# Shorter runs of context products, and two small attention steps on GpSimd, in an eight-core cross-attention layer

**Trace summary.** How to read it: one execution, slowest core, us unless ns; L and a number is a source line. 1 busy time by engine, 2 the same in 40 slices (tenths; PEclk the granted TensorE clock), 3 DMA queues, 4 the chain that set the end, 5 groups by cost and what they waited for, 6 DMA issues and landing times.

```text
span 335.8 us, 6048 instructions; the slowest of 8 cores (332.1 to 335.8 us)
## 1 busy us (share of the span) xinstructions
PE 311.4 (93%) x2404; PEld 234.0 (70%) x2404; DVE 214.5 (64%) x287; ACT 193.2 (58%) x368; POOL 126.9 (38%) x92
## 2 busy tenths in 40 slices
PE   3799989999979999999999999999999999899995
PEld 3789979999979986666566555655555655566674
DVE  2479891433839997775867868868867964620053
ACT  3375762442821147775766766867847857955620
POOL 2000520110500114466365365554545744725510
PEclk9899979999999999999999999999999999999999
DMA  6997979995083000791981962954985807925833
GB/s 168 250 331 227 247 219 235 268 268 153 0 210 76 0 2 0 133 208 34 187 187 31 174 169 47 191 136 85 166 245 98 156 0 135 203 104 100 152 128 125
DMA packets 22636, 49.08 MB, mean 146 GB/s; under 512 B 2768, under 2 KB 12496, under 8 KB 22608
## 3 DMA queue, kind: packets, MB, share of 16 engines
q1 hardware_dynamic: 18000, 31.92, 34.6%
q0 software_dynamic: 4608, 16.78, 26.8%
HBM read 23.82 MB, written 3.15 MB: 80 GB/s over the span
## 4 chain that ended last, share of the span: by engine, by line
PE 70%; DVE 12%; DMA 9%; ACT 3%; POOL 2%; issue 1%; SPq 1%; ACTq 0%; POOLq 0%
PE bank L956 14%; PE first L929 13%; PE bank L942 13%; PE first L989 7%; DVE part_max L703 6%; PE bank L970 5%; DMA wq_raw<-in_wq 5%; PE bank L851 4%; PE bank L841 4%; PE first L851 3%; PE bank L853 2%; POOL chunk L426 2%; DMA k_stack<-keys 2%; PE first L841 2%; DMA ctx_raw<-in_ctxT 2%; DVE attn_parts L742 2%
## 5 line engine op out<-in xcount | busy, mean ns | idle before, releaser
L584 ACT ACTIVATE probs<-bank 128x512 f32<-128x512 f32 (+1 forms) x208 | 113.3, 597 | 40.3 <-PE bank L942 37.6
L703 DVE TENSOR_REDUCE part_max<-first 128x1 f32<-128x804 f32 x128 | 121.7, 981 | 22.9 <-PE first L929 21.7
L929 PE MATMUL first<-k_stack,q_stack 96*128 96x402 f32 x256 | 69.2, 359 | 9.7 <-DVE part_max L703 7.2
L942 PE MATMUL bank<-q_stack,k_stack 128*128 128x512 f32 (+1 forms) x208 | 74.9, 418 | 1.4 <-ACT probs L584 1.4
L452 POOL TENSOR_TENSOR run_sum<-probs 128x1024 f32<-128x1024 f32 x24 | 58.8, 2448 | 42.7 <-ACT probs L584 24.1
L929 PEld LDWEIGHTS first<-k_stack,q_stack 96*128 96x128 f32 x256 | 44.1, 189 | 27.1 <-DVE part_max L703 16.2
L942 PEld LDWEIGHTS bank<-q_stack,k_stack 128*128 128x128 f32 (+1 forms) x208 | 37.0, 185 | 20.9 <-issue 10.3
L956 PE MATMUL bank<-probs,values 128*32 128x256 f32 (+1 forms) x832 | 51.5, 383 | 0.0
L450 POOL DMA_DIRECT2D run_sum<-probs x32 | 27.8, 870 | 46.3 <-DMA run_sum<-probs 24.0
L956 PEld LDWEIGHTS bank<-probs,values 128*32 128x32 f32 (+1 forms) x832 | 23.7, 109 | 22.2 <-ACT probs L584 8.1
L811 PE MATMUL first<-x_parts,chunk 128*128 128x256 f32 x192 | 28.6, 311 | 7.6 <-ACT chunk L472 5.1
(11 more groups left out here) (83 smaller groups left out, 335.5 us busy)
## 6 DMA issues: line engine op xcount, KB each, us to landing
run_sum<-probs POOLq DMA_DIRECT2D x32, 512.0 KB, 5.4
k_stack<-keys SPq DMA_DIRECT2D x24, 201.0 KB, 4.1
wq_raw<-in_wq SPq DMA_DIRECT2D x7, 512.0 KB, 9.3
ctx_raw<-in_ctxT SPq DMA_DIRECT2D x16, 192.0 KB, 6.7
q_stack<-q_scr SPq DMA_DIRECT2D x24, 128.0 KB, 3.5
wo_raw<-in_wo SPq DMA_DIRECT2D x5, 512.0 KB, 5.4
wq_raw<-in_wkv SPq DMA_DIRECT2D x8, 256.0 KB, 4.0
ctx_raw<-in_ctxT SPq DMA_DIRECT2D x16, 128.0 KB, 4.0
```

The lines of the kernel that those rows point to most:

```text
L584: nc.scalar.activation(probs[0:rows, t, h * BANK:(h + 1) * BANK], second[j % NSB][0:rows, :], ACT.Exp, scale=SCALE).then_inc(exp_done, 1)
L703: nc.vector.tensor_reduce(part_max[:, u, half:half + 1], first[:, 2 * half:2 * half + 2, 0:CH], AX.XY, ALU.max).then_inc(first_read, 1)
L929: last = nc.tensor.matmul(first[:, c, 0:CH], q_stack[n % NS][0:S3, u * P:(u + 1) * P], k_stack[n % NS][0:S3, c * CH:(c + 1) * CH], start=T ...
L942: nc.tensor.matmul(second[j % NSB][0:rows_of(kt), :], k_stack[n % NS][:, kt * P:kt * P + rows_of(kt)], q_stack[n % NS][:, h * BANK:(h + 1) ...
```

**Timings so far.**

| what | whole span |
|---|---|
| span of the 8 cores | 332.1 to 335.8 us |
| busy TensorE / VectorE / ScalarE / GpSimd | 93% / 64% / 58% / 38% |
| chain that ended last: TensorE / VectorE / DMA / ScalarE / GpSimd | 70% / 12% / 9% / 3% / 2% |
| idle time of VectorE ahead of its maxima (L703), mostly waiting for the first scores | 22.9 us |
| idle time of ScalarE ahead of its exponentials (L584), mostly waiting for the second scores | 40.3 us |
| granted TensorE clock from slice 8 on, in tenths | 9 or more |

**Task.**

```python
def _lora_linear(x, W, A, B):
    return x @ W + SCALING * (x @ A @ B)
...
q = _lora_linear(hidden_states, Wq, Aq, Bq).reshape(bsz, q_len, NH, HD)
k = _lora_linear(traces, Wk, Ak, Bk).reshape(bsz, t_len, NKV, HD)
v = _lora_linear(traces, Wv, Av, Bv).reshape(bsz, t_len, NKV, HD)
...
scores = jnp.einsum('bhqd,bhtd->bhqt', q, k) / jnp.sqrt(jnp.asarray(HD, q.dtype))
attn = jax.nn.softmax(scores, axis=-1)
context = jnp.einsum('bhqt,bhtd->bhqd', attn, v)
...
out = _lora_linear(context, Wo, Ao, Bo)
return hidden_states + out
```

**Modification.** The batches of a head become five, and the last of them moves from slot 2 to slot 3 of the next head; none has more than four tiles or blocks. The copy, the reciprocals and the high part move with it by one slot. Division and low part of heads 0 to 6 are written into GpSimd's list, behind the adds of tiles 5 and 9; those of the last head stay on VectorE. The three slots with a second pair of first scores become 1, 6 and 11.

```diff
-EXTRA_PAIRS = (3, 6, 9)
+EXTRA_PAIRS = (1, 6, 11)
...
-CONTEXTS = {5: (0, 1, 2, 3), 8: (4, 5, 6), 11: (7, 8, 9), NT + 2: (10, 11, 12)}
-BLOCKS = {8: ((None, 0),), NT + 2: ((0, None), (1, None), (None, 12), (2, None))}
+CONTEXTS = {5: (0, 1, 2), 8: (3, 4, 5, 6), 10: (7, 8), NT: (9, 10, 11), NT + 3: (12,)}
+BLOCKS = {10: ((None, 0),), NT: ((0, None),), NT + 3: ((None, 12), (1, None), (2, None))}
...
-COPY_SLOT = 2
-RECIP_SLOTS = (3, 4, 5)
-DIVIDE_SLOT = 7
-HIGH_SLOT = 8
-LOW_SLOT = 11
+COPY_SLOT = 3
+RECIP_SLOTS = (4, 5, 6)
+DIVIDE_BEHIND, LOW_BEHIND = 5, 9
+HIGH_SLOT = 9
...
+            def divide(n):
+                pool.wait_ge(recip_done, (n + 1) * len(RECIP_SLOTS))
+                nc.gpsimd.tensor_tensor(attn[:, :], context[:, 0, :], recip, ALU.mult).then_inc(attn_done, 1)
+
+            def attn_low(n):
+                pool.wait_ge(attn_hi, n + 1)
+                nc.gpsimd.tensor_tensor(attn_parts[:, n, 1, :], attn[:, :], attn_parts[:, n, 0, :].bitcast(F32),
+                                        ALU.subtract).then_inc(attn_lo, 1)
+
             for n in range(NKV):
                 for i, (j, tile) in enumerate(ADD_ORDER):
                     add_tile(n, j, tile)
                     if (n, i) == (0, 1):
                         add_values(NT - 1)
+                    if n >= 1 and tile == DIVIDE_BEHIND:
+                        divide(n - 1)
+                    if n >= 1 and tile == LOW_BEHIND:
+                        attn_low(n - 1)
...
-                    if n >= 1 and t == DIVIDE_SLOT:
-                        divide(n - 1)
-                    if n >= 1 and t == LOW_SLOT:
-                        attn_low(n - 1)
...
-            for t in CONTEXTS[NT + 2]:
+            batch(NKV - 1, NT)
+            for t in CONTEXTS[NT + 3]:
                 context_tile(NKV - 1, t)
-            for which in BLOCKS[NT + 2][:-1]:
+            for which in BLOCKS[NT + 3][:-1]:
                 denominators(NKV - 1, which)
             for u in range(UN):
                 o_product(u, O_TILES)
-            denominators(NKV - 1, BLOCKS[NT + 2][-1])
+            denominators(NKV - 1, BLOCKS[NT + 3][-1])
```

More of the change, by code:

```diff
@@ L734, in take_reciprocals, with divide_last, attn_low_last @@
                     nc.vector.transpose(recip, columns.unsqueeze(2).broadcast_to([P, QN // HD, HD])).then_inc(recip_done, 1)
-            def divide(n):
-                dve.wait_ge(recip_done, (n + 1) * len(RECIP_SLOTS))
+            def divide_last():
+                dve.wait_ge(recip_done, NKV * len(RECIP_SLOTS))
                 nc.vector.tensor_tensor(attn[:, :], context[:, 0, :], recip, ALU.mult).then_inc(attn_done, 1)
-            def attn_low(n):
-                dve.wait_ge(attn_hi, n + 1)
-                nc.vector.tensor_tensor(attn_parts[:, n, 1, :], attn[:, :], attn_parts[:, n, 0, :].bitcast(F32),
+            def attn_low_last():
+                dve.wait_ge(attn_hi, NKV)
+                nc.vector.tensor_tensor(attn_parts[:, NKV - 1, 1, :], attn[:, :], attn_parts[:, NKV - 1, 0, :].bitcast(F32),
                                         ALU.subtract).then_inc(attn_lo, 1)
@@ L797, in _ @@
                 take_reciprocals(NKV - 1, i)
-            divide(NKV - 1)
-            attn_low(NKV - 1)
+            divide_last()
+            attn_low_last()
             low_xa(1, oa_bank)
```

**Forecast.** TensorE and VectorE were taken to pace each other in attention; 1.6 us saved less 0.3 us refill gave 1.3 us for each of five heads, 6.5 us, so 337.0 became about 331 us, range 326.5 to 335.5.

**After the run.** The kernel needs nearly the same time, 0.47% less.

The change makes the kernel a little faster: the ratio to before is 0.9953, with a 95% interval of 0.993 to 0.9975. That is 0.47%, about 1.6 us of some 338 us, where 6 us were forecast. The ratio goes by the runs in which no die was slowed; the medians of all 20 runs each, 337.08 us after and 339.16 us before, lie 2.1 us apart. The profiled execution after took 337.05 us, with a span of 334.9 us on its slowest core. From slice 13 on, and so in all heads, the granted clock is 9 tenths or more in both profiles; slice 12 of each shows 7.

What follows compares the result with a forecast made beforehand.

Steps and rivals of the forecast that it cites:

- the forecast's sum: Attention heads: 1.6 us saved less 0.3 us for a refill, 1.3 us for each of five heads, 6.5 us.
- The forecast's own way to no gain: Attention: copy in slot 3 still holds up VectorE's maxima, leaving only the fifth batch's refill, 0.3 us over seven heads: 339 us.
- half of the 3.2 us: Steady attention head: of about 3.2 us waiting and refills around batches, 1.6 us would be saved.
- One more batch: Attention head: the refill of one more batch on TensorE would cost 0.3 us.
- a long batch by itself makes TensorE wait: Last batch of a head, 3.2 us without scores: VectorE and ScalarE run out of work, then TensorE waits for a maximum.
- The low part on VectorE: Attention: 1727 ns on average for 256 columns on VectorE, each time making the maxima behind it late; it goes.
- The last two heads give nothing: End of attention: the last two heads have few maxima left, so no saving was counted there.

**Why the prediction was wrong.**

**The direction and the engine moves were right; the size was off by a factor of four.** The gain came from the low part (the subtraction in `attn_low`), for which the forecast's sum had no term of its own. The forecast was 331 us (326.5 to 335.5), by 6 us faster; the measured ratio is 0.9953, about 1.6 us. The main cause of the outcome is that the gain lay in a collision of VectorE with GpSimd, worth about 2.2 us in the five steady heads, and that the new batches gave most of that back. With division and low part moved to GpSimd and nothing else changed, the kernel's ratio was 0.9922 (0.9896 to 0.9947) and all heads took 23.53 us, where they had alternated between 23.55 and about 24.6 us. With the batches, the copy slot and the second pairs added, heads took 23.84 us, and the ratio was 0.9953. The two steps took GpSimd 1.02 to 1.06 us each, where 0.74 us had been estimated, and as expected TensorE had no wait for them. The forecast's own way to no gain, that VectorE's freed time becomes idle time, came in part: VectorE was busy 10.9 us less, and its idle time ahead of its maxima rose from 22.9 to 40.2 us; but not by the way it named, the copy, behind which TensorE no longer waited.

**The step that failed: half of the 3.2 us that a head spends beyond TensorE's own work would be saved.** The sum had a head of 23.55 us, one of the short ones, become 1.3 us shorter; such a head became 0.3 us longer (23.84 us). The 3.2 us are there: of the 23.55 us, 20.3 us are matmuls at their steady rates. But they were read as mostly waiting around the long last batch. That batch (three tiles and four blocks, 3.2 us) leads to 2.0 us of chain on ScalarE and VectorE (copy 0.61, transpose 0.45, maximum 0.89):

```profile
272.31 0.61 ACT context L593
...
272.94 0.45 DVE attn L727
273.39 0.89 DVE part_max L703
...
274.32 0.63 PE first L929 x2
```

In those 2.0 us TensorE had two pairs of first scores and three second scores to run, 4 x 0.185 + 3 x 0.23 = 1.4 us. Some 0.6 us were lost there, of the order of the one wait of 0.5 us that the trace shows. With the other stall of that head, a maximum that the chain hung on (1.07 us, of which TensorE filled 0.60 us), VectorE and ScalarE cost TensorE about 1.1 us in all. Most of the rest were scores that run slower than at their steady rate: the first behind a batch, 0.43 us for 0.23, and four pairs of first scores, 0.60 to 0.64 us for 0.37.

**Cutting the batches moved the stall and put more returns on the chain.** After the change TensorE still waits for VectorE at two places a head, for about 0.5 us each, though no longer behind the copy. In the chain of a head its second scores take 24 in 6.88 us, which is 1.4 us over the steady 0.23 us each; with the old batches and the two steps on GpSimd it was 22 in 6.10 us, 1.0 us over. The first second score behind a batch takes 0.43 us for 0.23, and after the change five such returns stand in the chain of a head, with the old batches three, as the one behind the last batch ran while the chain was on the copy. Batches and first scores take another 0.15 us more, and the time that TensorE could not fill beside other engines is 0.2 us less: 0.3 + 0.15 - 0.2 is about the 0.3 us by which the two heads differ (23.85 against 23.55 us). The slots of the second pairs are not what made the heads longer: put back alone, they left heads at 23.88 us, although the waits for VectorE fell from 10 to 5. No run moved the copy alone, so its share is open.

**One more batch was charged 0.3 us, and measured less.** With the two steps on GpSimd, one batch of the old order cut in two, and nothing else, made a head 0.12 us longer (23.65 against 23.53 us), and there the price stood at the products: 24 of them took 1.57 us in two batches and 1.43 us in one. The Trainium skill (TensorEngine Tiling (Array Packing), Key Properties) states that a change of tiling mode drains TensorE; the trace agrees with a price on both sides of a batch, 0.43 us for 0.23 at the first score behind it and 0.14 us for the products of one more batch, as context tiles are 32 columns wide and scores 128.

**That a long batch by itself makes TensorE wait was the wrong picture.** With the two steps on GpSimd, two batches joined into one of seven, so that three were left, made heads 0.38 us longer (23.91 against 23.53 us). But behind the long batch TensorE went on at its usual pace, and the chain hung on VectorE in the slots that had lost their batch: there a maximum takes VectorE 0.98 us and the scores of a slot with one pair take TensorE 0.83 us. This suggests, from the chain of that one run, that a batch lets VectorE catch up, and that its idle time in a batch, which was read as loss, is largely the balance between the two.

**The low part on VectorE was rightly named, but not understood.** Its mean of 1727 ns was taken as a cost in every head, with late maxima behind it each time, which a mean can't show. Alone it takes 0.43 us. The rest was waiting for a GpSimd add, and only the heads where it began close to the add's start paid for it, with 2.6 to 3.2 us over the eight cores and, on the slowest core, a head of 24.5 to 24.65 us; where it began 1.0 us behind the add's start it took 1.66 us, and the head was short. The division, which moved with it, was not held: it took 0.38 to 0.43 us in every head before. The head that the sum was built on, 23.55 us, was one of the short ones, so the sum took a gain of 1.3 us from heads that had nearly none. The Trainium skill (SBUF — State Buffer, Who interferes with whom) states that a VectorE instruction with two SBUF inputs contends with a GpSimd instruction that reads SBUF; the trace agrees, as the low part ended 0.27 to 0.30 us behind the add in long and short heads alike, on all eight cores. The two halves of the change don't add up because either one takes these long heads away: with the new batches and both steps still on VectorE, the low part collided in every second head (1.94 us against 0.48), and heads took 23.83 us all the same, ratio 0.9963 (0.9938 to 0.9988).

**"The last two heads give nothing" was also off.** From ScalarE's first copy of maxima in slot 8 of head 6 to the end it was 335.8 - 282.58 = 53.2 us before and 334.9 - 282.49 = 52.4 us after, on the slowest core of each; by the means of eight cores, which differ among themselves by over 1 us, 53.1 and 52.5 us. A wait of TensorE of 1.4 us for an exponential in head 6, where ScalarE itself had waited 0.60 us for a transfer of weights, is gone after the change; which part of the change removed it was not tested. With 282.58 - 162.42 = 120.16 us against 282.49 - 162.91 = 119.58 us for the five heads ahead of it, 0.6 + 0.8 = 1.4 us are accounted for, of the 1.6 us measured.

**What to carry to other kernels.**

Read several repetitions of a loop before taking one as its price: here heads alternated by 1 us, the sum was built on a short one, and all that could be had lay in the long ones. Before a wait is charged to a long block of work, look at what the waiting engine could still run in it: of 2.0 us of chain on other engines only 0.6 us were lost, and each cut of the block has its own price, 0.12 us a head here. When a change has two parts, ask whether both remove the same wait; here one alone gave shorter heads (23.53 us) than both (23.84 us).

**What the runs showed of the hardware.**

A VectorE subtraction of two SBUF tensors of 128x256 took 0.43 us alone and 1.66 to 3.16 us beside a GpSimd add of 2.4 to 2.7 us; in every steady head of the kernel before, on all eight cores, it ended 0.27 to 0.30 us behind the add, also where it had begun 0.15 us ahead of it (3.16 us). The same subtraction on GpSimd took 1.05 us in every head. TensorE's first 512-column product behind products on 32-column tiles took 0.43 us in the chain (0.38 us behind a batch of eight), against 0.23 us for the following ones, and 24 products on 32-column tiles took 0.14 us more in two batches than in one.
